# Sixteen result buffers, tables on another tile and another order of the last batch's rows in an AdaLN transformer block

### What is the reference?

```python
sa, ca, ga, sb, cb, gb = chunks of silu(c) @ wmod           # one row per batch
h = layernorm(x) * (1 + ca) + sa
x = x + ga * gated_linear_attention(h)                      # 4 heads, a scan over 512 tokens
h = layernorm(x) * (1 + cb) + sb
probs = softmax(h @ router_w.T);  vals, idx = top_k(probs, 2)
for e in range(8):
    w = sum(where(idx == e, vals, 0))
    y = gelu(h @ w1[e].T) @ w2[e].T                         # 128 -> 512 -> 128
    out = out + w[:, None] * y
x = x + gb * out
```

### What was edited?

Four things are edited.

1. `Ids` has 16 tiles and `YS` 16: the second eight YS tiles are slices of QB, a tile of the attention that batch 7 is the last to use. An early block j uses tile j and waits for no earlier block; a late block uses tile j mod 8 and waits for the block before in that tile. Blocks 8 to 15 count on a new semaphore, ysc8.
2. The scratch tiles `LeE` and `Le` lie on `Xh` instead of Stage, and `early_table` waits for the transposes of batch 7's Xh on PE instead of for `w_lo`.
3. On POOL batch 7's scatter stands ahead of block 6's results.
4. On DVE `slots` and `softmax` of batch 7 and the three late tables move ahead by one block each.

```diff
-        Ids = [sb(f"Ids{r}", [P, BH, 2], U32) for r in range(TURN)]
+        Ids = [sb(f"Ids{r}", [P, BH, 2], U32) for r in range(EB)]
...
-        LeE = Stage[:].rearrange("p a n -> p (a n)")[:, 0:2 * EB * E].rearrange("p (a j e) -> p a j e", a=2, e=E)
+        LeE = Xh[:].rearrange("p c d -> p (c d)")[:, 0:2 * EB * E].rearrange("p (a j e) -> p a j e", a=2, e=E)
         BlE = sa("BlE", [P, 4, EB])
+        YS += [QB[:].rearrange("p h t -> p (h t)").rearrange("p (r h d) -> p r h d", h=BH, d=D)[:, r] for r in range(EB - TURN)]
...
+        def slot_of(j, r):
+
+            return j if is_early(j) else r
+
+        def slot_free(eng, j, r, turn):
+
+            if not is_early(j):
+                wait(eng, f"ysc{r}", (turn - EB // TURN + 1) * (16 * BH))
...
-                     "p2_project:7 0-5 p3_scatter:6 p3_rows:7 6 p3_scatter:7 7-15", early,
+                     "p2_project:7 0-5 p3_scatter:6 p3_rows:7 p3_scatter:7 6-15", early,
...
-                wait(act, f"ysc{r}", turn * (16 * BH))
+                slot_free(act, j, r, turn)
...
-                dve.wait_ge(s["w_lo"], E)
+                dve.wait_ge(s["xT1"], B)
...
-                wait(dve, f"ysc{r}", turn * (16 * BH))
-                v.tensor_copy(Ids[r][:], XR[r % RING][:, :, D:RW].bitcast(U32)).then_inc(s["ids"], 1)
+                slot_free(dve, j, r, turn)
+                v.tensor_copy(Ids[slot_of(j, r)][:], XR[r % RING][:, :, D:RW].bitcast(U32)).then_inc(s["ids"], 1)
...
-                     "9 p3_slots:7 p3_softmax:7 10 table2 11 table3 12 table4 13-15", early,
+                     "p3_slots:7 p3_softmax:7 9 table2 10 table3 11 table4 12-15", early,
```

More of the change, by code:

```diff
@@ L164, in build_program @@
         NbI = sa("NbI", [P, 2, E], I32)
-        Le = Stage[:].rearrange("p a n -> p (a n)")[:, 0:2 * LATE * E].rearrange("p (a j e) -> p a j e", a=2, e=E)
+        Le = Xh[:].rearrange("p c d -> p (c d)")[:, 0:2 * LATE * E].rearrange("p (a j e) -> p a j e", a=2, e=E)
         Bl = sa("Bl", [P, 4, LATE])
         NbE = sa("NbE", [P, 6, E])
-        LeE = Stage[:].rearrange("p a n -> p (a n)")[:, 0:2 * EB * E].rearrange("p (a j e) -> p a j e", a=2, e=E)
+        LeE = Xh[:].rearrange("p c d -> p (c d)")[:, 0:2 * EB * E].rearrange("p (a j e) -> p a j e", a=2, e=E)
         BlE = sa("BlE", [P, 4, EB])
+        YS += [QB[:].rearrange("p h t -> p (h t)").rearrange("p (r h d) -> p r h d", h=BH, d=D)[:, r] for r in range(EB - TURN)]
         a_ctx.close()
@@ L198, in build_program @@
                  "gelu w1_b y_ps ysum ygb yfin ysum_p ygb_p yfin_p out_dma silu_act silu_dve rk01 rows_ab oT_ps held "
-                 "cnt_e cnt_sb xin0 xin1 route place2 ys ids xblk0 xblk1 xblk2 xblk3 ysc0 ysc1 ysc2 ysc3 ysc4 ysc5 ysc6 ysc7 xin2 vg oT ").split()
+                 "cnt_e cnt_sb xin0 xin1 route place2 ys ids xblk0 xblk1 xblk2 xblk3 ysc0 ysc1 ysc2 ysc3 ysc4 ysc5 ysc6 ysc7 ysc8 xin2 vg oT ").split()
         names += [f"y_in{b}" for b in range(B)]
@@ L379, in _ @@
             for r in range(TURN):
-                sp.wait_ge(s[f"ysc{r}"], 16 * BH * len(range(r, NBLK, TURN)))
+                sp.wait_ge(s[f"ysc{r}"], 16 * BH * (1 + len(range(EB + r, NBLK, TURN))))
+            sp.wait_ge(s[f"ysc{TURN}"], 16 * BH * (EB - TURN))
             yv = y_dram.rearrange("(b p n) d -> p b (n d)", p=P, b=B)
@@ L470, in scatter @@
             def scatter(b, u):
-                wait(pool, "held", b + 7 if last(b) else b + 6 if isinstance(b, int) and b == EARLY else b)
+                wait(pool, "held", b + 6 if isinstance(b, int) and b >= EARLY else b)
                 wait(pool, "slotu", b + 1)
@@ L484, in c @@
             def c(j, r, turn):
-                wait(pool, "held", j + B if not isinstance(j, int) or j >= 7 else j + B - 1 if j == 6 else j + B - 2)
+                wait(pool, "held", j + B if not isinstance(j, int) or j >= 6 else j + B - 2)
                 wait(pool, "ys", j * BH + BH)
                 carry_wait()
+                to = slot_of(j, r)
                 for half in range(BH):
                     nc.gpsimd.indirect_dma_start(
-                        y_dram, bass.IndirectOffsetOnAxis(ap=Ids[r][:, half, 0:1], axis=0), YS[r][:, half, :], None,
-                        bounds_check=TOP * N - 1, oob_is_err=False).then_inc(s[f"ysc{r}"], 16)
+                        y_dram, bass.IndirectOffsetOnAxis(ap=Ids[to][:, half, 0:1], axis=0), YS[to][:, half, :], None,
+                        bounds_check=TOP * N - 1, oob_is_err=False).then_inc(s[f"ysc{min(to, TURN)}"], 16)
             step, early = block_pipeline(nothing, nothing, c)
@@ L678, in c @@
                 wait(act, "y_ps", j + 1)
-                wait(act, f"ysc{r}", turn * (16 * BH))
+                slot_free(act, j, r, turn)
                 wait(act, "ids", j + 1)
+                to = slot_of(j, r)
                 y = bank_y(j, r)[:, 0:BT].rearrange("p (h d) -> p h d", h=BH)
                 for half in range(BH):
-                    nc.scalar.activation(YS[r][:, half, :], y[:, half, :], ACT.Copy,
-                                         scale=Ids[r][:, half, 1:2].bitcast(F32)).then_inc(s["ys"], 1)
+                    nc.scalar.activation(YS[to][:, half, :], y[:, half, :], ACT.Copy,
+                                         scale=Ids[to][:, half, 1:2].bitcast(F32)).then_inc(s["ys"], 1)
             step, early_blocks = block_pipeline(a, b, c)
```

### What does the profiler show before the change?

The page is one execution under the profiler, slowest core; times in us unless marked ns, Lnnn a source line. Parts: engine busy times, 40 slices in busy tenths (PEclk is TensorE's granted clock), DMA queues, the critical chain, the costliest instruction groups (busy, mean ns, idle before and its releaser), DMA issues.

```text
span 504.3 us, 8593 instructions
## 1 busy us (share of the span) xinstructions
PE 384.7 (76%) x2306; PEld 315.4 (63%) x2307; DVE 338.8 (67%) x871; ACT 272.2 (54%) x583; POOL 250.0 (50%) x271
## 2 busy tenths in 40 slices
PE   3839689598688688698698565799996999999500
PEld 1216376485465555475475455699996999999500
DVE  2345668798999998999999935766773334444067
ACT  2574675846845846736737710556663565565300
POOL 4021132446346357256266261235778888876642
PEclk9968879769798799779779775789999999999955
DMA  7600000001001001001001002011234322221085
GB/s 215 213 0 22 1 0 22 0 18 48 0 23 42 0 23 42 0 26 37 0 27 47 1 32 53 22 54 44 82 111 128 102 73 82 73 66 46 7 328 171
DMA packets 27633, 28.79 MB, mean 57 GB/s; under 512 B 4525, under 2 KB 22336, under 8 KB 27472
## 3 DMA queue, kind: packets, MB, share of 16 engines
q1 hardware_dynamic: 23056, 19.92, 13.2%
q0 software_dynamic: 4544, 8.47, 5.2%
HBM read 16.62 MB, written 12.67 MB: 58 GB/s over the span
## 4 chain that ended last, share of the span: by engine, by line
PE 51%; DVE 20%; issue 12%; ACT 10%; POOL 3%; DMA 2%; SPq 2%; DVEq 0%; ACTq 0%; POOLq 0%
PE ps L1292 11%; PE ps L1164 5%; PE ps L1180 4%; PE ps L1278 4%; PE ps L1280 3%; PE ps L1279 3%; PE ps L1149 3%; PE ps L1178 2%; PE ps L1131 2%; DVE KT L813 2%; ACT L585 2%; DVE Xh L910 2%; ACT L577 2%; PE ps L1128 2%; PE ps L1135 2%
## 5 line engine op out<-in xcount | busy, mean ns | idle before, releaser
L490 POOL DMA_INDIRECT expert_out<-YS,Ids x78 | 82.7, 1060 | 23.4 <-issue 21.2
L1292 PE MATMUL ps<-W,G 128*128 x624 | 77.1, 278 | 0.0
L480 POOL DMA_INDIRECT expert_rows<-HR,SlotI x64 | 64.6, 1009 | 20.8 <-issue 20.8
L1292 PEld LDWEIGHTS ps<-W,G 128*128 128x128 f32 x624 | 74.4, 195 | 0.0
L668 ACT ACTIVATE G<-ps 128x512 f32<-128x512 f32 x78 | 46.4, 599 | 9.1 <-PE ps L1280 4.0
L1278 PE MATMUL ps<-XThi,W1b 128*128 128x256 f32 x156 | 48.7, 312 | 2.4 <-DVE XTlo L1063 1.4
L1057 DVE CAST W1b<-W 128x1024 fp32r x39 | 27.7, 711 | 32.7 <-PE ps L1280 28.1
L684 ACT ACTIVATE YS<-ps,Ids 128x128 f32<-128x128 f32 x78 | 24.4, 365 | 45.4 <-PE ps L1292 44.2
L1280 PE MATMUL ps<-XThi,W1b 128*128 128x256 f32 x156 | 45.5, 292 | 0.0
L1279 PE MATMUL ps<-XTlo,W1b 128*128 128x256 f32 x156 | 45.4, 291 | 0.0
L1149 PE MATMUL ps<-Wvg,HT 128*128 128x512 f32 x64 | 36.0, 691 | 12.1 <-ACT Sg L583 12.1
(11 more groups left out here) (207 smaller groups left out, 873.3 us busy)
## 6 DMA issues: line engine op xcount, KB each, us to landing
XR<-expert_rows SPq DMA_DIRECT2D x39, 130.0 KB
Y<-expert_out SPq DMA_DIRECT2D x8, 512.0 KB, 7.0
Stage<-in_w1T SPq DMA_DIRECT2D x8, 256.0 KB, 2.8
W<-in_w2T SPq DMA_DIRECT2D x1, 2048.0 KB, 8.6
out<-X SPq DMA_DIRECT2D x8, 256.0 KB, 2.6
expert_out<-YS,Ids POOLq DMA_INDIRECT x78, 2.4
expert_rows<-PadRow SPq DMA_DIRECT2D x9, 130.0 KB, 2.9
expert_rows<-HR,SlotI POOLq DMA_INDIRECT x64, 2.3
```

The lines of the kernel that those rows point to most:

```text
L480: nc.gpsimd.indirect_dma_start(rows_dram, bass.IndirectOffsetOnAxis(ap=SlotI[u][:, k, c:c + 1], axis=0), HR[u][:, k, c, :], None, bounds_c ...
L490: nc.gpsimd.indirect_dma_start(y_dram, bass.IndirectOffsetOnAxis(ap=Ids[r][:, half, 0:1], axis=0), YS[r][:, half, :], None, bounds_check=T ...
L1292: ins = mm(bank_y(j, r)[:, half * D:(half + 1) * D], G[r % 2][:, k, t], w2, start=(k == 0), stop=(k == KH - 1))
```

### How long did it take before?

| | us |
|---|---|
| median of 3 runs | 504.85 |
| range of the runs | 503.63 to 506.3 |
| the profiled execution's own time | 506.09 |
| its span in the trace | 504.3 |
| PE busy | 384.7 (76%) |
| DVE busy | 338.8 (67%) |
| ACT busy | 272.2 (54%) |
| POOL busy | 250.0 (50%) |

### What happened to the run time?

Faster: a run takes 2.7% less time than it did.

| | before | changed |
|---|---|---|
| median of the runs on one chip, us | 505.58 (4 runs, 503.63 to 506.42) | 491.64 (4 runs, 490.65 to 492.51) |
| profiled execution, its own time and span, us | 506.09, 504.3 | 492.51, 490.7 |

The ratio is 0.9728, with a 95% interval from 0.9698 to 0.9758: the kernel is faster by 13.9 us in the medians and by 13.6 in the spans. Forecast were -13.1 and 491.8 us.

What follows compares the result with a forecast made beforehand. PE's two long waits were taken as the bound: 9.76 us at the drain's head (scratch tile taken) and 4.03 for block 16's rows. Head -10.5 and restart -2.6 sum to -13.1, from 504.85 to 491.8 us; range 488.1 to 496.5.

Steps and rivals of the forecast that it cites:

- The table: Drain's head, DVE: early table starts at 295.58 instead of 305.16, PE's L1178 at 298.87, mask at 301.3, norm at 303.9.
- The collision: Drain's head: batch 6's four norm instructions on DVE run beside POOL's subtraction W; price 1.3 us, between 0 and 1.28.
- The sends beside a busy DVE: Drain's head, POOL: batch 5's eight scatter row sends grow by 0 to 1.9 us beside DVE's work; 0.4 taken.
- PE idles before it as before (2.64 us): PE before b(0): the same idle time as before, 2.64 us, so blocks 0 and 1 stay at the lower clock.
- the head: Drain's start up to b(0): tables on Xh bring b(0) to 311.45, worth -10.5 us, bounds -11.4 and -8.3.
- Block 0's rows: SP's load of block 0: lands 309.0 to 310.4, PE needs it at 309.7; taken as 0.1 us late.
- The late start: Block 16's load: PadAt and everything behind it on SP come 1.0 us earlier, block 16's rows at 386.8.
- PE late by its own work: Late blocks: DVE's new order makes b(12) 1.3 us late; PE's wait covers it and leaves 1.7 us idle.
- The clock: PE at block 16: after 1.7 us idle it stays at the upper level, worth -1.6 us, bounds 0 and 1.6.
- The buffers: DVE before a(14) and a(15): sixteen buffers alone give 0; going without them here would cost some 3 us.
- Both moves are needed: Before block 16: without POOL's earlier scatter, batch 7's rows land at 384.2 against the last pad at 383.4.
- The rivals: POOL in place of the table, 493.9 (0.12); restart gives nothing, 494.3 (0.14); wait renamed, 502.2 (0.05); slower clock, 511.2 (0.03).

Runs made afterwards that it cites:

- the sixth experiment: Changed kernel with POOL's subtraction W for batch 7 moved behind batch 6's modulation: 492.63 us, ratio 0.975 against the kernel before.
- PE kept busy: Changed kernel with three further 4-pass matmuls, results unread, while PE waits for batch 6's modulated rows: 492.03 us, ratio 0.9745 against the kernel before.
- the head alone: Kernel before with only the two scratch tiles moved to Xh and the early table's wait changed: 494.25 us, ratio 0.9783.
- the changed kernel's second trace: Changed kernel unaltered, run again on the chip of the run with TensorE kept busy: 492.28 us, ratio 0.9749 against the kernel before.

### Why the prediction held

The time, the two parts and their mechanisms came out as forecast. That the two times agree to 0.2 us is in part luck: with a fourth run the median of before rose by 0.73, and the gain came out 0.8 larger than forecast. Point by point:

- **The table** started at 295.50 (forecast 295.6), L1191 at 298.88 (298.87), the mask at 301.37 (301.3), the norm at 303.97 (303.9). That PE would run this stretch at its upper clock was right: the two matmuls of L1191 take 0.67 where those of L1178 took 1.19.
- **The collision** was sized 1.3 and is 1.04. The row named for it gives 1.73 (2.85 less 1.12), more than the bound of 1.28 set beside it, so that row didn't carry the 1.3; the bound did. The Trainium skill, SBUF — State Buffer, section "Who interferes with whom", says that DVE's tensor_scalar can take the port pair that it shares with GpSimd, and that whoever comes second is blocked for the whole instruction; the sixth experiment's 1.11 against 2.15, and 0.21 against 1.29, agree with it.
- **The sends beside a busy DVE** grew by 0.12 us, not 0.4: the last one started at 302.98 instead of 302.86, and the longest of the eight took 1.08. The 620 against 3100 ns of the Trainium skill, SBUF — State Buffer, section "SBUF: two separate sides", which the prediction weighed, don't show here.
- **"PE idles before it as before (2.64 us)"** was wrong: it is 3.67, because PE finishes its chunks sooner. This, and not the load of block 16, is PE's longest wait in the drain. The clock has fallen before the transposes of batch 6 instead of behind them, and they take 1.12 us instead of 0.69. That is why b(0) came at 311.63 and not at 311.45, and the head gave 10.32 instead of 10.5. With PE kept busy the same transposes took 0.66.
- **Block 0's rows**, taken as 0.1 late, were in time: PE's transposes of them follow those of batch 6 without a wait.
- **The late start**, sized -1.0, is -1.88 in one trace and -0.93 in the other. PadAt gained 1.29: slots began 0.96 earlier with respect to b(0) (at 356.35, so 44.72 behind it, against 45.68), nearly the 1.0 worked out, and the way from there to PadAt became 0.33 shorter. The rest is the landing of the last pad (2.93 before, 2.21 and 3.26 after), for which the sum had no spread.
- **PE late by its own work** was forecast as b(12) 1.3 late and 1.7 idle before block 16; b(12) waited 0.92, and the idle times are 0.60 and 1.69.
- **The clock**, -1.6 by the row of 1.57 us idle that was nearest, came out at -1.55.
- **The buffers**: 0 alone (right), and 3.9 or 2.95, by the trace of the changed kernel, for "some 3" as the price of going without them there. The estimate counted the wait alone; the clock fell behind this idle time, too.
- **"Both moves are needed"** was right and too small. Without the move on POOL the rows were worked out to land at 384.2, 0.8 behind the pads; it was 2.87 or 1.92 in block 16's start, and 1.41 more in the clock. What failed there is the bound of 3.7 on a row's landing (4.11), the 9.1 us from the first send to the last (9.6), and that the clock wasn't counted again. The bound failed in the changed kernel, too: in its second trace the last row took 4.2 us. The pads still decided, since the last of them landed just behind it.

The rivals fall one by one: POOL doesn't take the table's place (sends under 1.1), the restart gives 2.5 to 3.4, no wait with another name stands before L1191 (0.18), and the drain is back at the upper clock by 321, after blocks 0 and 1, as forecast.

What the prediction saw only in part is how the three edits at the restart hang together. Take any one of them out, and mask to end is 199.7 to 199.9, the same as with the head alone (199.61): in these traces, one for each kernel, any two of them without the third are worth nothing, and so are the buffers alone. With all three it is 195.8 to 196.8 in four traces. The medians are less sharp: 493.27 to 495.51 with one taken out, 494.25 with the head alone, 491.64 to 492.63 with all three. Pads, rows and buffers each hold PE by themselves, at block 16 or 14, and the clock's 1.5 us is only kept where all three are short.

### What carries over to other kernels?

An idle time that starts in front of a piece of work whose inputs have long been there is worth looking up in the code: here a scratch tile on a busy buffer held DVE for 9.6 us and PE behind it, and moving it gave three quarters of the gain. Where several limits end within a microsecond of each other, removing one shows nothing in the time, as the buffers alone did; work out all that would come next, and move them together. After an idle time count the clock as well as the wait: at the restart it was worth about as much as the wait itself.

### What was not expected of the hardware?

- **The same code up to the second mask ended 3 us apart**: 292.03 to 295.01 in eleven executions. Distances behind the restart agree far better (17 to end: 111.28 to 111.63), so that part of the spread between runs of a kernel can have its place there. Why wasn't tested.
- **Landing times spread**: the last of the eight pads, the same DMA each time, landed 2.21 to 3.47 us after its issue in the traces where it stands in the chain (2.21, 2.30, 2.34, 2.93, 3.01, 3.25, 3.26, 3.41, 3.47), and 4.2 us with eight buffers, where it doesn't. In the six of these traces where its landing can be read, the last row send of batch 7 spread with it: 3.1, 2.9, 3.6, 4.0, 4.2 and 4.3 us where the pad took 2.21, 2.30, 2.93, 3.01, 3.26 and 3.47 (with eight buffers 3.5 beside 4.2). So pads and rows are mostly late together. Why wasn't tested; it isn't the chip alone, since 2.34 and 3.47 come from the same one. That row send in the changed kernel's second trace (duration in ns, start, time to landing):

```profile
L491 POOL DMA_INDIRECT expert_rows<-HR,SlotI x1: 979/979/979, 366.8 to 366.8; - x1
...
DMA to landing us min/median/max: 4.2/4.2/4.2
```

- **The clock against the idle time before it**: at block 16 it stayed at its upper level after 0.56, 0.60, 1.67, 1.69 and 1.76 us, and the following step was slow after 2.95, 3.40, 4.03, 4.39 and 4.41. With PE kept busy at the head it fell after 2.29 us, and only when PE was at work again: PE came back at 314.25, and the windows show 0.92 from 314 and 0.50 from 315. The same shows with the buffers alone: PE came back at 387.38, and the windows show 1.00 from 387, 0.92 from 388 and 0.50 from 389.
